# Four transformer layers on one core: routing, slot layout and scatter of layers 1 and 3 merged into one stage

**Profile.** The page is one execution under the profiler, slowest core; times in us unless marked ns, Lnnn a source line. Parts: engine busy times, 40 slices in busy tenths (PEclk is TensorE's granted clock), DMA queues, the critical chain, the costliest instruction groups (busy, mean ns, idle before and its releaser), DMA issues. The chain is left out here.

```text
span 3725.3 us, 76296 instructions
## 1 busy us (share of the span) xinstructions
PE 2976.9 (80%) x23925; PEld 2111.7 (57%) x23926; DVE 2305.7 (62%) x5054; ACT 1691.5 (45%) x2884; POOL 1206.2 (32%) x1311
## 2 busy tenths in 40 slices
PE   5996899999979987999807999995554999724980
PEld 4885232222238876899805777773333777624980
DVE  5887566656335556044386665657997788752653
ACT  3774788888834432333203444442443566400110
POOL 1111455555514432610051222220000777433005
PEclk9998899999989998999958999997776999866995
DMA  2001444444340006622222111100001433312224
GB/s 98 15 15 33 117 130 115 125 119 130 97 157 16 14 23 218 245 70 70 70 82 87 37 41 35 42 28 15 1 0 69 138 116 116 129 62 85 92 89 128
DMA packets 197391, 304.33 MB, mean 82 GB/s; under 512 B 23808, under 2 KB 134528, under 8 KB 191104
## 3 DMA queue, kind: packets, MB, share of 16 engines
q1 hardware_dynamic: 184816, 268.49, 22.9%
q0 software_dynamic: 12432, 34.10, 2.8%
HBM read 215.46 MB, written 78.64 MB: 79 GB/s over the span
## 5 line engine op out<-in xcount | busy, mean ns | idle before, releaser
L2249 ACT ACTIVATE params<-L0f_Z,params 128x1024 f32<-128x1024 f32 x512 | 532.9, 1113 | 95.6 <-PE L0f_Z L2306 95.4
L2225 POOL TENSOR_TENSOR L0f_mixed<-L0f_mixed,L0f_gated 128x512 f32<-128x512 f32 x240 | 322.7, 1344 | 307.7 <-DVE L0f_gated L2471 306.2
L2306 PE MATMUL L0f_Z<-params,L0f_w_stacked 128*128 128x512 f16 x1024 | 299.1, 391 | 41.6 <-ACT params L2249 23.3
L2471 DVE SCALAR_TENSOR_TENSOR L0f_gated<-L0f_O,params 128x512 f32<-128x512 f32 x240 | 180.1, 750 | 223.9 <-PE L0f_O L2315 198.7
L841 POOL TENSOR_TENSOR L2x_probs<-L2x_probs,L2x_recip_den 128x512 f32<-128x512 f32 x128 | 133.2, 1041 | 457.3 <-DVE L2x_recip_den L1046 457.3
L2315 PE MATMUL L0f_O<-params 128*32 128x512 f32 x2048 | 276.8, 613 | 0.5 <-ACT params L2249 0.5
L2306 PEld LDWEIGHTS L0f_Z<-params,L0f_w_stacked 128*128 128x128 f16 x1024 | 71.0, 99 | 298.5 <-ACT params L2249 258.4
L1935 ACT ACTIVATE L1ftiles_hidden<-L1ftiles_H,L1ftiles_b_tile 128x128 f32<-128x128 f32 x292 | 83.4, 369 | 196.1 <-PE L1ftiles_H L1958 196.1
L1036 DVE TENSOR_REDUCE L2x_row_max<-L2x_S 128x4 f32<-128x512 f32 x128 | 88.1, 689 | 131.5 <-PE L2x_S L953 131.5
L859 ACT ACTIVATE L2x_qT<-L2x_gen 128x512 f32<-128x512 f32 x64 | 38.2, 597 | 258.1 <-PE L2x_gen L934 258.1
L2054 POOL DMA_INDIRECT L1fcombine_gathered<-rows_out_dram,L1f_slots x64 | 61.9, 967 | 280.1 <-PEq L2036 256.4
(11 more groups left out here) (508 smaller groups left out, 7570.5 us busy)
## 6 DMA issues: line engine op xcount, KB each, us to landing
params<-gates_dram SPq DMA_DIRECT2D x512, 128.0 KB, 3.1
params<-side_dram SPq DMA_DIRECT2D x32, 1024.0 KB, 4.9
keysT_dram<-L1fplace_keysT SPq DMA_DIRECT2D x32, 512.0 KB, 3.0
L2x_kT<-keysT_dram SPq DMA_DIRECT2D x32, 512.0 KB, 3.9
rows_in_dram<-L1froute_zero SPq DMA_DIRECT2D x2, 4864.0 KB, 23.5
L1ftiles_rows<-rows_in_dram SPq DMA_DIRECT2D x76, 128.0 KB, 2.0
rows_in_dram<-L3froute_zero SPq DMA_DIRECT2D x2, 4864.0 KB, 22.9
L3ftiles_rows<-rows_in_dram SPq DMA_DIRECT2D x76, 128.0 KB, 2.0
```

The costliest lines, as they stand in the source:

```text
L2225: pool.tensor_tensor(acc[:, b.slot, m % KT, :], acc[:, b.slot, m % KT, :], tmp[:, m % 2, :], ALU.add).then_inc(mixed, 1)
L2249: act.activation(hid[:, n % 4, :, :], Z[:, n % 2, :, :], ACT.Gelu, bias=w["b1"][:, n // 4:n // 4 + 1]).then_inc(hid_ready, 1)
L2306: mm = pe.matmul(Z[:, n % 2, s, :], w1s[:, e, :], stack[:, b.slot, t, 2 * half + s, :], start=True, stop=True)
L2471: dve.scalar_tensor_tensor(out=out, in0=O[:, m % 2, :], scalar=w["b2"][:, e:e + 1], in1=gb[:, e % AHEAD, m % KT, :], op0=ALU.add, op1=ALU. ...
```

**Old kernel.**

| what | us |
|---|---|
| median of 3 runs (3723.75 to 3725.43) | 3724.42 |
| the profiled execution's own time | 3727.05 |
| its span in the profile | 3725.3 |
| layer 1: `route` starts | 1392.2 |
| layer 1: first VectorE operation of `place` | 1450.5 |
| layer 1: first scatter starts | 1473.7 |
| layer 1: first GpSimd operation of `compute_tiles` | 1572.3 |
| layer 3: first scatter starts | 3313.9 |

**Reference program.**

```python
# layer 1's feed-forward; layer 3's has the same routing (8 experts, the best 2)
def _L1_ffn_ref(x, Wg, bg, W1, b1, W2, b2, gamma, beta):      # x is the layer-normalized input
    logits = jnp.einsum('bsd,de->bse', x, Wg) + bg
    topk_vals, topk_idx = jax.lax.top_k(logits, TOP_K)         # TOP_K = 2
    topk_w = jax.nn.softmax(topk_vals, axis=-1)
    h = jax.nn.relu(jnp.einsum('bsd,edf->bsef', x, W1) + b1)
    eo = jnp.einsum('bsef,efd->bsed', h, W2) + b2
    ...
# layer 2's attention, the keys
    kh = (k @ Wk).reshape(B, Sk, N_HEADS, D_K).transpose(0, 2, 1, 3)   # 256 -> 16 x 64
```

**Modification.**

- `route` and `place` become one stage, `prepare`, with no barrier between them. Rows go through in 16 turns of two tiles. They are normalized straight into the buffer that is scattered from, and GpSimd's copy is gone. The transposes and the logits have two PSUM buffers each.
- The statistics are finished once for all 32 tiles, where `route` did it per four tiles. In layer 1 the statistics of each row tile are taken at the end of its turn in layer 1's attention; in layer 3 they are taken at the start of `prepare`.
- The slots' rows are set to zero during layer 1's attention, in 19 stores, and not again in layer 3.
- Of layer 2's 128 key tiles two are projected before the first turn, two in each turn, four before the counts, and the other 90 after them, as all but four were before. TensorE waits for layer 2's weights at the start of the stage; their load is issued there.
- In layer 1 the logits' product takes 8 columns of the routing weights instead of 128.

```diff
 # performer_phase (layer 1's attention)
+            tiles = sh.dram["rows_in"].rearrange("(j p) d -> p j d", p=P)
+            sp.wait_ge(zero_set, 1)
+            for b in range(2, BATCH):
+                following(Turn(0, b))
+                if 6 <= b < 6 + ZEROS:
+                    at = (b - 6) * ZERO_TILES
+                    sp.dma_start(tiles[:, at:at + ZERO_TILES, :],
+                                 zero[:, :].unsqueeze(1).broadcast_to([P, ZERO_TILES, D])).then_inc(zeroed, 16)
...
+            def measure(b):
+                dve.wait_ge(banks.emptied("proj"), banks.until_emptied("proj", b))
+                detach_wait(dve)
+                dve.bn_stats(sh.row_stats[:, b.n, :], sh.x[:, b.n, :]).then_inc(measured, 1)
...
                 if not first:
                     add_out(b.plus(-1))
+                    measure(b.plus(-1))
 # experts_phase
-        route(nc, sh, phase, w, c, kept, lg, rows_in, next_phase)
-        place(nc, sh, phase, c, lg[:, :, :], gate, slot, share, expert, kept, rows_in, next_phase)
+        prepare(nc, sh, phase, w, c, lg[:, :, :], gate, slot, share, expert, kept, rows_in, next_phase)
 # prepare: SyncE
+                sh.load_params(sp, next_phase)
                 load(0)
                 load(1)
 # prepare: ScalarE
+            def empty_rows(t):
+                act.wait_ge(turned, t + 1)
+                if t:
+                    act.wait_ge(routed, t)
+                act.activation(xnT[:, :, :], X[:, t % 2, :, :], ACT.Copy).then_inc(xT_ready, 1)
...
+            empty_keys(0, FIRST_KEYS)
+            for t in range(TURNS):
+                empty_rows(t)
+                empty_keys(FIRST_KEYS + TURN_KEYS * t, FIRST_KEYS + TURN_KEYS * (t + 1))
             act.wait_ge(centered, 1)
             act.activation(gate[:, :, :], gate[:, :, :], ACT.Exp).then_inc(exped, 1)
             if keys_ahead:
+                empty_keys(ROUTE_KEYS, HALVES * KTILES)
 # prepare: TensorE
+            def turn_rows(t):
+                pe.wait_ge(xn_ready, t + 1)
+                if t >= 2:
+                    pe.wait_ge(xT_ready, t - 1)
+                for k in range(KT):
+                    for j in range(G):
+                        mm = pe.transpose(X[:, t % 2, k, j * P:(j + 1) * P], kept[:, t * G + j, k * P:(k + 1) * P], c["ident"])
+                mm.then_inc(turned, 1)
+
+            def logits(t):
+                pe.wait_ge(xT_ready, t + 1)
+                if t >= 2:
+                    pe.wait_ge(logits_out, t - 1)
+                for j in range(G):
+                    for k in range(KT):
+                        mm = pe.matmul(L[:, t % 2, j * LW:(j + 1) * LW], xnT[:, k, j * P:(j + 1) * P], w["wg"][:, k, 0:LW],
+                                       start=(k == 0), stop=(k == KT - 1))
+                mm.then_inc(routed, 1)
...
+            sh.wait_params(pe, phase)
             if keys_ahead:
                 sh.wait_params(pe, next_phase)
-                project_keys(0)
+            project_keys(0, FIRST_KEYS)
+            turn_rows(0)
+            for t in range(TURNS):
+                if t + 1 < TURNS:
+                    turn_rows(t + 1)
+                project_keys(FIRST_KEYS + TURN_KEYS * t, FIRST_KEYS + TURN_KEYS * (t + 1))
+                logits(t)
+            project_keys(ROUTE_KEYS, COUNT_KEYS)
             pe.wait_ge(chosen_ready, 1)
...
             if keys_ahead:
-                for n in range(1, HALVES):
-                    project_keys(n)
+                project_keys(COUNT_KEYS, HALVES * KTILES)
 # prepare: VectorE
+            norm_steps = Steps(dve, norm_step, 0)
+            if not measured:
+                for b in range(BATCH):
+                    last = dve.bn_stats(norm.stats[:, b, :], sh.x[:, b, :])
+                norm_steps.link(last)
+            norm.finish(dve, norm_steps)
+            for t in range(TURNS):
+                for b in range(t * G, (t + 1) * G):
+                    last = norm.apply(dve, kept[:, b, :], sh.x[:, b, :], b)
+                last.then_inc(xn_ready, 1)
+                if t >= 2:
+                    add_bias(t - 2)
+            add_bias(TURNS - 2)
+            add_bias(TURNS - 1)
```

More of the change, by code:

```diff
@@ L78, with __init__ @@
     STEPS = 2 + RSQRT_STEPS
-    def __init__(self, core, group, name="ln"):
+    def __init__(self, core, group, name="ln", stats=None):
         self.group = group
-        self.stats = core.sb(name + "_stats", [P, group, 6])
+        self.stats = core.sb(name + "_stats", [P, group, 6]) if stats is None else stats
         self.mean_var = core.sb(name + "_mean_var", [P, group, 2])
@@ L200, in __init__ @@
                        for s in range(2)]
+        self.row_stats = ctx.enter_context(nc.sbuf_tensor("row_stats", [P, BATCH, 6], F32))
         self.kstab = ctx.enter_context(nc.sbuf_tensor("neg_kstab", [P, 1], F32))
@@ L1197, in performer_phase @@
         xn = core.sb("xn", [P, D])
+        zero = core.sb("zero", [P, D])
         xnT = core.sb("xnT", [P, KT, P])
@@ L1220, in performer_phase @@
             "heads_normed", "den_step", "k_squared", "bias_scaled"))
+        zero_set, zeroed, measured = core.sem("zero_set"), core.sem("slots_zeroed"), core.sem("rows_measured")
+        ZEROS, ZERO_TILES = 19, (SLOT_TILES + TILES_AHEAD) // 19
         block = ctx.enter_context(nc.Block())
@@ L1236, in _ @@
                 sh.load_params(sp, next_phase)
[L1237 to L1241, removed]
+            tiles = sh.dram["rows_in"].rearrange("(j p) d -> p j d", p=P)
[6 more added lines that the diff above has]
+                                 zero[:, :].unsqueeze(1).broadcast_to([P, ZERO_TILES, D])).then_inc(zeroed, 16)
+            sp.wait_ge(zeroed, ZEROS * 16)
         @block.gpsimd
@@ L1271, in _ @@
             pool.memset(v[:, :, :, :], 1.0).then_inc(v_set, 1)
+            pool.memset(zero[:, :], 0.0).then_inc(zero_set, 1)
             sh.wait_params(pool, phase)
@@ L1541, in _ @@
             add_out(Turn(0, BATCH - 1))
-            dve.wait_ge(banks.emptied("proj"), banks.until_emptied("proj", Turn(0, BATCH - 1)))
+            measure(Turn(0, BATCH - 1))
+            dve.wait_ge(measured, BATCH)
 def first_of_max(dve, steps, scores, best, marks, iota, n, size):
@@ L1594, in experts_phase, with prepare @@
         expert = core.sb("tile_experts", [P, TILES + TILES_AHEAD], I32)
-        route(nc, sh, phase, w, c, kept, lg, rows_in, next_phase)
-        place(nc, sh, phase, c, lg[:, :, :], gate, slot, share, expert, kept, rows_in, next_phase)
+        prepare(nc, sh, phase, w, c, lg[:, :, :], gate, slot, share, expert, kept, rows_in, next_phase)
         compute_tiles(nc, sh, phase, w, c, expert, rows_in, rows_out, relu, NF)
         combine(nc, sh, phase, w, slot, share, kept, rows_out, relu)
-def route(nc, sh, phase, w, c, kept, lg, rows_in, next_phase):
-    G = 4
+def prepare(nc, sh, phase, w, c, lg, gate, slot, share, expert, kept, rows_in, next_phase):
+    E, G = 8, 2
@@ L1605, in route @@
     TURNS = BATCH // G
-    T = G * P
-    E = 8
+    TILES = SLOT_TILES + TILES_AHEAD
+    measured = phase == "L1f"
+    keys_ahead = next_phase == "L2x"
+    LW = E if keys_ahead else P
     with ExitStack() as ctx:
[L1609 to L1700, removed]
@@ L1703, in place @@
[L1703 to L1708, removed]
+        core = Core(nc, ctx, phase + "prepare")
+        norm = Norm(core, BATCH, stats=sh.row_stats)
         big = lambda name: core.sb(name, [P, BATCH, E])
-        rest, marks, chosen, place_, sums, more = (big(n) for n in ("rest", "marks", "chosen", "place", "sums", "more"))
+        rest, marks, chosen, place_, sums = (big(n) for n in ("rest", "marks", "chosen", "place", "sums"))
@@ L1711, in place @@
+        more = rest
         best, second, total = (core.sb(n, [P, BATCH]) for n in ("best", "second", "total"))
@@ L1714, in place @@
         owner = core.sb("owner", [P, TILES])
-        R = core.ps("R", [P, BATCH * E])
-        C = core.ps("C", [P, BATCH * E])
+        xnT = core.sb("xnT", [P, KT, G * P])
+        X = core.ps("X", [P, 2, KT, G * P])
+        L = core.ps("L", [P, 2, BANK])
+        R, C = (X[:, k, :, :].rearrange("p k t -> p (k t)")[:, 0:BATCH * E] for k in range(2))
+        xn_ready, turned, xT_ready, routed, logits_out, norm_step = (core.sem(s) for s in (
+            "xn_ready", "xn_turned", "xnT_ready", "logits_ready", "logits_out", "norm_step"))
         step, exped, centered, chosen_ready, counted = (core.sem(s) for s in (
@@ L1719, in place @@
         placed, scattered = core.sem("slots_ready"), core.sem("rows_scattered")
-        keys_ahead = next_phase == "L2x"
         if keys_ahead:
-            G, KTILES, T = 2, 4, 2 * P
-            HALVES = BATCH // G * 2
+            KG, KTILES = 2, 4
+            T = KG * P
+            HALVES = BATCH // KG * 2
             wk = sh.params(next_phase)["wk"]
             cT = core.sb("ctxT", [P, 2, KT, T])
-            keys = core.sb("keysT", [P, 2, G, KTILES, P])
```

(67 more changed lines are left out.)

**Forecast.** Layer 1's stage was taken to end with the key projections before and the scatter after, with routing turns bounded by TensorE. Sum: 3724.4 + 0.6 - 12 - 10, about 3703 us, between 3691 and 3714.

**Outcome.** Run time stayed within half a per cent, down by 0.38%.

The changed kernel takes 3707.93 us in the median (3706.80 to 3713.73, 5 runs) beside 3723.87 us of the kernel before: a ratio of 0.9962, 95% interval 0.995 to 0.9974, 15.9 us less. The profiled execution took 3711.66 us with a span of 3709.9 us.

What follows compares the result with a forecast made beforehand.

Steps and rivals of the forecast that it cites:

- layer 3's gain: Layer 3's routing, 58.8 us before: statistics, aggregation and root once, then 16 turns, about 48 us, saving about 10 us.
- the attention: Layer 1's attention: the moved row statistics fill VectorE's 2.58 us waits, so only the last one shows, about +0.6 us.
- layer 1's term: Layer 1's stage: merged routing and layout with key tiles in the turns end it about 12 us earlier.
- the scatter ends the stage about 12 us earlier than the keys did: Layer 1's stage: scatter starts near 1475 us and ends near 1557 us, after the remaining key tiles near 1541 us.
- TensorE mostly idle in the routing before: Routing in the kernel before: TensorE mostly idle while VectorE repeats thirteen short statistics steps per four row tiles.
- The strongest way to the other side: Layer 1: late weights and 5.5 us routing turns at half clock delay the scatter by over 45 us, about 3745 us.

**Why the prediction was right, and where it missed.**

The forecast was 3703 us, 21 less than before, in a range from 3691 to 3714; the kernel took 3707.9, 15.9 less. The direction, the size of layer 3's gain and the attention came out as forecast; layer 1's term was more than twice too large. A stage is counted here from VectorE's first operation in it to the first load of the expert tiles.

**The main cause of the 15.9 us is layer 3's routing: it took 49.2 us instead of 58.6, and with its statistics finished per four row tiles again nothing of the gain was left.** Layer 3's stage went from 167.6 to 157.7 us, 9.9 us less, of which the routing is 9.5. In the kernel before, VectorE went through statistics, aggregation and the twelve steps of the root for every four row tiles, 4.4 us each time, and the groups followed each other every 6.4 us. A ninth group was worked whose rows nobody used; it cost nothing, as VectorE still waited 1.0 us for the last logits behind it. Now all this takes 15.6 us once, and the turns of two tiles follow every 1.90 us; VectorE's busy time in the routing fell from 47.6 to 28.2 us. With the groups of four put back alone, the stage took 172.6 us and the kernel 3723.5 us, the time of before.

That does not give the single finish the whole 9.9 us. With the groups put back, VectorE waited 16.8 us in all for logits, where it waited 2.0 us in the kernel before, since the merged stage adds the bias in another place of its order. Without the 11.2 us of these waits that stand ahead of further statistics the routing would take about 53 us, by an estimate from these figures. That is 4 us more than in the changed kernel and 6 less than in the kernel before. How the gain divides among the single finish, the missing barrier (1.0 us of idle VectorE before), GpSimd's missing copy and the shorter turns was not tried and stays open; the zero stores, put back, made layer 3's stage only 0.1 us longer.

The forecast's term was 10 us. Two of its sizes were off and nearly cancelled: statistics, aggregation and root were put at 17.6 us and took 15.6, the turns with the tail were put at about 30 us and took 33.6. The chain is cheap to do once, since its steps hardly grow with their width: 0.16 us on 4 columns, 0.19 us on 32. The Trainium skill, "VectorE: DVE Perf Modes", section "The TRN2 errata — SBUF-src ops pay a fixed extra latency per instruction", says that such operations pay a fixed cost per instruction, which larger operands spread. These two lengths agree with it.

**Layer 1 gave 5.0 us, not 12.** The step that failed is the sentence that the scatter ends the stage about 12 us earlier than the keys did. Its mechanism was right: the keys were emptied by 1548.5 us and the scatter's last issue came at 1560.7. Two sizes were off.

- The first scatter started 85.8 us after the stage's start and not 83. The first two key tiles ran at a granted clock of 0.50 and took about 3.5 us where 1.7 were put. A turn was put at 2.8 us and took 3.01, because the four short products, put at 0.5 us, held TensorE for 0.81. The weights landed 1 us earlier than put, and the layout took 19.4 us where 20 were put.
- The forecast set the scatter's end, 1557 us, against the emptying of the last key tile, 1568.5 us, as if the same followed on both. Behind the last key tile 3.6 us passed until the next stage's first load; behind the last scatter's record 7.7 us pass. Layer 3's stage showed that tail already in the kernel before, 7.6 us.

The forecast also called TensorE mostly idle in the routing before. It was busy for 34 of layer 1's 58 us there, at a mean granted clock of 0.73.

**What the forecast did not see is that layer 1's stage held changes of different effect.**

- The key tiles in the turns and the wait for their weights at the head put TensorE on the scatter's chain. With the tiles taken out of the turns, the wait behind the routing, and the logits as wide as in layer 3, the stage took 159.5 us instead of 174.8 and the kernel 3694.0 us. With five turns ahead of the wait and 12 key tiles fewer in the routing the stage took 166.3 us. What the wait and the tiles cost each by itself is not shown.
- The zero stores' move was the condition for it: put back ahead of the weights' load, they make layer 1's stage 25.4 us longer, and the kernel, 3733.6 us, slower than before.
- The statistics in layer 1's attention changed nothing that can be measured. Taken in the stage, 10.55 us of VectorE, they leave the kernel at 3709.2 us, since the rows are then ready just when TensorE is done with its first key tiles.

**The attention.** A cost of 0.6 us was forecast, by VectorE's 2.58 us of idle time in each turn. The turns kept their 8.73 us, and the last statistic took 0.5 us.

**The rest of the sum.** The two profiles differ by 15.4 us. The stages are 9.9 and 5.0 us of that. Layer 1's stage starts 2.2 us later, of which 0.5 is the last statistic. And layer 3 from its first load of the expert tiles on took 2.7 us less, nearly all in the expert tiles: 218.4 us instead of 221.1 from that load to the first gather of the results, with no edit in them. In their first 20 us the granted clock was 0.84 instead of 0.68. The forecast had 0.6 us for the first of these two and nothing for the second, and that they nearly cancel is luck. The five kernels with the changed layer 3 stage took 218.4 to 218.7 us for these tiles; the kernel before, the one with the statistics by four and the one with the zero stores took 220.7 to 221.3. So the 2.7 us seem to go with layer 3's stage; why the clock rose earlier was not tried.

**The strongest way to the other side** was forecast as late weights and routing turns at half the clock. The weights landed in time; half the clock held through several of layer 1's turns only in the kernels that had turns without key tiles and with 8-column logits.

**What to carry to other kernels.**

Count what a dependent chain of short operations costs per group and try it once over all groups: one pass took 15.6 us here, where eight groups of 4.4 us make 35, and its steps are 0.03 us longer. When a run puts one part of a change back, see whether its order brings a new wait, as it did here, before its whole price is given to that part. Before work is moved ahead to fill an idle engine, see what it then waits for: the key tiles were all emptied 20 us earlier, but the chain that now ends the stage got a 13.6 us wait at its head and turns of 3.01 us, where turns without key tiles took 1.90. When a stage's end changes hands from one engine to another, price the new one's tail from a stage where it already ends the work.

**What the runs showed of the hardware.**

The granted clock was worth 10 us of one routing. A routing without key tiles ran at 1.2 GHz for all of its 16 turns when its logits took 8 columns of the weights, 2.62 us a turn; with 128 columns and nothing else changed the clock rose to 2.4 GHz within the first turns, which then took 1.90 us. In the changed kernel, with key tiles between 8-column products, the clock was 0.88 in the ten microseconds after 1411 us and 1.00 from 1421 us on.

After the last indirect scatter 7.6 to 7.7 us passed before the next stage's first load wherever the scatter ended the stage, and 8.0 us in the one kernel whose last key tile was emptied within 2 us of it. Behind the last emptied key tile and its store it was 3.6 to 3.7 us. What the difference consists of was not tried.
